# Contraction without GpSimd, its running sums one channel late on VectorE, and input statistics in 256-token chunks

**Profile.** How to read it: one execution, slowest core, us unless ns; L and a number is a source line. 1 busy time by engine, 2 the same in 40 slices (tenths; PEclk the granted TensorE clock), 3 DMA queues, 4 the chain that set the end, 5 groups by cost and what they waited for, 6 DMA issues and landing times. The chain is left out here.

```text
span 3149.4 us, 41753 instructions
## 1 busy us (share of the span) xinstructions
PE 2514.5 (80%) x12694; PEld 1856.9 (59%) x12694; DVE 2261.2 (72%) x3681; ACT 1341.8 (43%) x1714; POOL 1327.1 (42%) x1106
## 2 busy tenths in 40 slices
PE   0006999999999979999899997398988898789776
PEld 0004666666666657777777776165655665488664
DVE  7887888888888758888888887576766676416444
ACT  0005888888888855555555554022212222100000
POOL 1007888888888613333333333144444444400000
PEclk9999999999999989999999999699999999859998
DMA  8756888888888666666666664699999999868999
GB/s 357 305 218 243 318 316 313 316 313 309 312 310 311 264 242 249 248 252 249 240 242 249 249 251 168 236 377 371 377 384 379 365 384 393 297 193 330 417 419 407
DMA packets 248407, 958.49 MB, mean 304 GB/s; under 512 B 31218, under 2 KB 31730, under 8 KB 245875
## 3 DMA queue, kind: packets, MB, share of 16 engines
q1 hardware_dynamic: 213936, 885.64, 74.2%
q10 hardware_dynamic: 34370, 71.54, 5.9%
HBM read 549.22 MB, written 407.90 MB: 304 GB/s over the span
## 5 line engine op out<-in xcount | busy, mean ns | idle before, releaser
L806 POOL TENSOR_TENSOR ct_total_sq<-ct_total_sq,ct_o_sq 128x2048 f32<-128x2048 f32 x64 | 306.2, 4784 | 527.0 <-ACT ct_o_sq L790 527.0
L756 PE MATMUL ct_acc_ps<-ct_l_hi,ct_r_hi 128*128 128x512 f32 x1024 | 412.5, 403 | 100.9 <-DVE ct_r_lo L825 80.3
L1072 POOL TENSOR_TENSOR fi_square_sum<-fi_square_sum,fi_square 128x1024 f32<-128x1024 f32 x128 | 302.6, 2364 | 424.5 <-ACT fi_square L1043 424.5
L631 DVE SCALAR_TENSOR_TENSOR pj_lr<-pj_v_ps,layer_b_val,pj_sig 128x1024 f32<-128x1024 f32 x256 | 328.7, 1284 | 166.7 <-ACT pj_sig L568 164.6
L819 DVE SCALAR_TENSOR_TENSOR ct_l_lo<-ct_l,layer_mask_sq,ct_l_hi 128x512 fp32r<-128x512 f32 x256 | 304.4, 1247 | 151.5 <-ACT ct_l_hi L770 151.5
L757 PE MATMUL ct_acc_ps<-ct_l_lo,ct_r_hi 128*128 128x512 f32 x1024 | 405.6, 396 | 0.0
L758 PE MATMUL ct_acc_ps<-ct_l_hi,ct_r_lo 128*128 128x512 f32 x1024 | 405.6, 396 | 0.0
L1043 ACT ACTIVATE fi_square<-fi_x 128x1024 f32<-128x1024 f32 x128 | 135.4, 1058 | 597.9 <-DVE fi_x L1100 588.3
L469 POOL TENSOR_TENSOR pj_x<-pj_x,layer_gn_shift 128x512 f32<-128x512 f32 x256 | 331.0, 1294 | 29.9 <-DVE pj_x L597 29.9
L999 PE MATMUL fi_y_ps<-fi_scaled,layer_w_bd 128*128 128x512 f32 x512 | 278.6, 627 | 71.6 <-DVE fi_scaled L1083 71.4
L1083 DVE TENSOR_TENSOR fi_scaled<-fi_m,fi_s_ps 128x512 f32<-128x512 f32 x256 | 174.3, 681 | 198.1 <-DMA fi_m<-mixed_d 191.7
(11 more groups left out here) (176 smaller groups left out, 4863.6 us busy)
## 6 DMA issues: line engine op xcount, KB each, us to landing
lr_d<-pj_lr SPq DMA_DIRECT2D x128, 1024.0 KB, 5.7
pr_x<-in_x SPq DMA_DIRECT2D x16, 4096.0 KB, 12.5
pj_x<-in_x SPq DMA_DIRECT2D x32, 2048.0 KB, 12.1
gate_d<-pj_gout SPq DMA_DIRECT2D x128, 512.0 KB, 6.7
ct_l<-lr_d SPq DMA_DIRECT2D x64, 1024.0 KB, 7.0
ct_r<-lr_d SPq DMA_DIRECT2D x64, 1024.0 KB, 9.0
mixed_d<-ct_o SPq DMA_DIRECT2D x64, 1024.0 KB, 4.9
fi_m<-mixed_d SPq DMA_DIRECT2D x128, 512.0 KB, 14.3
```

What stands on the lines that cost most here:

```text
L631: dve.scalar_tensor_tensor(out=out[:, :, RG * (m % 2):RG * (m % 2) + RG], in0=v_ps[:, :].rearrange("p (q i) -> p q i", i=RG), scalar=keep. ...
L756: pe.matmul(bank, high, l_hi[b][:, :, k, :], start=(k == 0), stop=False)
L806: pool.tensor_tensor(total_sq[:, :, :, :], total_sq[:, :, :, :], om_sq[:, :, :, :], ALU.add).then_inc(total_sq_done, 1)
L1072: pool.tensor_tensor(square_sum[:, :, :], square_sum[:, :, :], square[:, :, :], ALU.add).then_inc(sum_done, 1)
```

**Starting point.**

- time, median of 3 runs: 3149.94 us (3147.69 to 3150.25)
- the profiled execution's own time: 3151.15 us
- its span: 3149.4 us
- mean granted TensorE clock (1 is 2.4 GHz): 0.958
- busy: TensorE, VectorE: 2514.5 us, 2261.2 us
- busy: ScalarE, GpSimd: 1341.8 us, 1327.1 us
- statistics, from the start to the end of the last `bn_stats`: 213.4 us
- first and last product of the contraction start at: 1139.5 us, about 1955 us

**Task.**

```python
x: (1, 512, 512, 64) f32
def layer0(x):                       # x + _L0_conv_ref(_gn(x), ...)
    xn = _ln(_gn(x), norm_w, norm_b) # _gn: 32 groups of 2 channels over all 512*512 tokens
    m = sequence_mask
    mask = (m[:, :, None] * m[:, None, :])[..., None]
    left  = (xn @ left_w + left_b) * mask * sigmoid(xn @ lgate_w + lgate_b)
    right = (xn @ right_w + right_b) * mask * sigmoid(xn @ rgate_w + rgate_b)
    gate  = sigmoid(xn @ ogate_w + ogate_b)
    out = einsum('bkjd,bkid->bijd', left, right)   # 64 channels, each 512x512x512
    out = _ln(out, onorm_w, onorm_b) @ out_w + out_b
    return x + out * gate
# layer 1: x + ifft2(12x12 modes of fft2(_gn(x)), mixed by w)
```

**Patch.** In `contract`, GpSimd only clears the totals. VectorE does both running sums, those of channel n - 1 while TensorE works on channel n; it copies out one bank and ScalarE three; ScalarE squares channel n - 1 ahead of its copies of channel n. In `prepare`, a chunk is 256 tokens a partition (8 MB, loaded in two halves, in the projection's block layout); the second of the two buffers is the projection's ring of four blocks, and the last chunk is the first 8 MB of x, so the ring holds the projection's first four blocks when the statistics end. The first and last chunks are taken in halves. The `bn_aggr` merge becomes weighted sums over all groups at once. The setup of the weights stands after two of eight chunks, before after eight of sixteen.

```diff
-STATS_T = 128
+STATS_T = 256
+STATS_ORDER = list(range(1, NCHUNK)) + [0]
 # prepare
-        xc = [t.sb(f"x{b}", [P, STATS_T, C]) for b in range(2)]
+        spare = t.sb("spare", [P, STATS_T, C])
+        xc = [spare[:, :, :], keep.ring[:, :, :, :, :].rearrange("p k g t c -> p (k g t) c")]
...
+            for i, n in enumerate(STATS_ORDER):
+                if i >= 2:
+                    sp.wait_ge(chunk_done, i - 1)
+                for h in range(2):
...
+                    sp.dma_start(half.rearrange("p (g t) c -> p g (t c)", t=WS),
+                                 x_v[n][:, rows * h:rows * h + rows, :]).then_inc(x_loaded[i % 2][h], DMA)
...
+                    for g in range(G):
+                        last = dve.bn_stats(stats[:, g, at:at + 6], xc[b][:, :, CG * g:CG * g + CG])
...
-            for g in range(G):
-                last = dve.bn_aggr(part[:, g, :], stats[:, g, :, :].rearrange("p n s -> p (n s)"))
...
+                dve.tensor_reduce(halves_sum[:, :], values[:, :, 0:2 * SPLIT], AX.X, ALU.add)
+                link(dve.tensor_reduce(wholes_sum[:, :], values[:, :, 2 * SPLIT:2 * SLOTS], AX.X, ALU.add))
...
 # project
-            for k in range(RING):
-                load(k, k)
...
-                    dve.wait_ge(x_loaded[m // UB % RING], DMA * k + DMA)
+                    at_least(dve, x_loaded[m // UB % RING], DMA * k)
 # contract, ScalarE
+            def square(n, b):
+                act.wait_ge(out_dve, n + 1)
+                act.wait_ge(out_act, 3 * n + 3)
+                if not is_zero(n):
+                    act.wait_ge(total_sq_done, n)
+                act.activation(om_sq[:, :, :, :], om[b][:, :, :, :], ACT.Square).then_inc(squared, 1)
             def body(n, b, j):
                 if has_next(n):
                     high(n + 1, 1 - b, j + b)
+                if not is_zero(n):
+                    square(n - 1, 1 - b)
...
-                for i in (1, 3):
+                for i in range(1, WT):
 # contract, GpSimd
-                pool.tensor_tensor(total_sq[:, :, :, :], total_sq[:, :, :, :], om_sq[:, :, :, :],
-                                   ALU.add).then_inc(total_sq_done, 1)
 # contract, VectorE
             def body(n, b, j):
-                if has_next(n):
-                    low(n + 1, 1 - b, j + b)
+                if not is_zero(n):
+                    add_total(n - 1, 1 - b)
...
-                for i in (0, 2):
-                    dve.wait_ge(summed, WT * n + i + 1)
-                    dve.tensor_copy(om[b][:, :, i, :], acc[b][i].rearrange("p (e j) -> p e j", e=2)).then_inc(out_dve, 1)
...
+                dve.wait_ge(summed, WT * n + 1)
+                dve.tensor_copy(om[b][:, :, 0, :], acc[b][0].rearrange("p (e j) -> p e j", e=2)).then_inc(out_dve, 1)
+                if has_next(n):
+                    low(n + 1, 1 - b, j + b)
                 if not is_zero(n):
...
-                dve.tensor_tensor(total[:, :, :, :], total[:, :, :, :], om[b][:, :, :, :],
-                                  ALU.add).then_inc(total_done, 1)
+                    add_square(n - 1)
```

More of the change, by code:

```diff
@@ L29 @@
 DMA = 16
-STATS_T = 128
+STATS_T = 256
 NCHUNK = TOK // (P * STATS_T)
+STATS_ORDER = list(range(1, NCHUNK)) + [0]
+SPLIT = 4
+SLOTS = SPLIT + NCHUNK - 2
 RG = 4
@@ L124, in prepare @@
         t = Tools(nc, ctx, "pr")
-        xc = [t.sb(f"x{b}", [P, STATS_T, C]) for b in range(2)]
-        stats = t.sb("stats", [P, G, NCHUNK, 6])
-        part = t.sb("part", [P, G, 2])
+        spare = t.sb("spare", [P, STATS_T, C])
+        xc = [spare[:, :, :], keep.ring[:, :, :, :, :].rearrange("p k g t c -> p (k g t) c")]
+        stats = t.sb("stats", [P, G, 6 * SLOTS])
+        dev = t.sb("dev", [P, G, 2 * SLOTS])
+        dev_sq = t.sb("dev_sq", [P, G, 2 * SLOTS])
+        halves_sum = t.sb("halves_sum", [P, G])
+        wholes_sum = t.sb("wholes_sum", [P, G])
+        inner_sum = t.sb("inner_sum", [P, G])
+        total = t.sb("total", [P, G])
         mean0 = t.sb("mean0", [P, G])
         var0 = t.sb("var0", [P, G])
-        dev = t.sb("dev", [P, G])
-        sq = t.sb("sq", [P, G])
-        spread = t.sb("spread", [P, G])
         ones = t.sb("ones", [P, P])
         mean_ps = t.ps("mean", [P, 256])
-        x_loaded = [t.sem(f"x_loaded{b}") for b in range(2)]
+        x_loaded = [[t.sem(f"x_loaded{b}{h}") for h in range(2)] for b in range(2)]
         ones_set = t.sem("ones_set")
@@ L140, in prepare @@
         spread_ready = t.sem("spread_ready")
-        x_v = x.rearrange("a h w c -> (a h w c)").rearrange("(n p t c) -> n p t c", p=P, t=STATS_T, c=C)
+        x_v = x.rearrange("a h w c -> (a h w c)").rearrange("(n g p f) -> n p g f", n=NCHUNK, p=P, f=WS * C)
         names = ["left", "lgate", "right", "rgate", "ogate"]
@@ L213, in _ @@
         def _(sp):
[L214 to L219, removed]
+            for i, n in enumerate(STATS_ORDER):
+                if i >= 2:
+                    sp.wait_ge(chunk_done, i - 1)
+                for h in range(2):
+                    half = xc[i % 2][:, STATS_T // 2 * h:STATS_T // 2 * h + STATS_T // 2, :]
+                    rows = GROUPS // NCHUNK // 2
+                    sp.dma_start(half.rearrange("p (g t) c -> p g (t c)", t=WS),
+                                 x_v[n][:, rows * h:rows * h + rows, :]).then_inc(x_loaded[i % 2][h], DMA)
         @block.gpsimd
@@ L256, in _ @@
             pe.wait_ge(spread_ready, 1)
-            pe.matmul(mean_ps[:, 0:G], ones[:, :], dev[:, :], start=True, stop=True).then_inc(mean_ready, 1)
+            pe.matmul(mean_ps[:, 0:G], ones[:, :], total[:, :], start=True, stop=True).then_inc(mean_ready, 1)
             pe.wait_ge(spread_ready, 2)
-            pe.matmul(mean_ps[:, G:2 * G], ones[:, :], spread[:, :], start=True, stop=True).then_inc(var_ready, 1)
+            pe.matmul(mean_ps[:, G:2 * G], ones[:, :], total[:, :], start=True, stop=True).then_inc(var_ready, 1)
         @block.vector
@@ L263, in _, with statistics @@
             link = chained(dve, step)
-            def statistics(n, b, j):
-                dve.wait_ge(x_loaded[b], DMA * j + DMA)
-                for g in range(G):
-                    last = dve.bn_stats(stats[:, g, n, :], xc[b][:, :, CG * g:CG * g + CG])
-                last.then_inc(chunk_done, 1)
[L271 to L277, removed]
+            def statistics(i):
+                b, done = i % 2, DMA * (i // 2) + DMA
+                if i in (0, NCHUNK - 1):
+                    for h in range(2):
+                        dve.wait_ge(x_loaded[b][h], done)
+                        at = 6 * (h if i == 0 else 2 + h)
+                        tok = slice(STATS_T // 2 * h, STATS_T // 2 * h + STATS_T // 2)
+                        for g in range(G):
+                            last = dve.bn_stats(stats[:, g, at:at + 6], xc[b][:, tok, CG * g:CG * g + CG])
+                else:
+                    for h in range(2):
+                        dve.wait_ge(x_loaded[b][h], done)
+                    at = 6 * (SPLIT + i - 1)
+                    for g in range(G):
+                        last = dve.bn_stats(stats[:, g, at:at + 6], xc[b][:, :, CG * g:CG * g + CG])
+                last.then_inc(chunk_done, 1)
+            for i in range(2):
+                statistics(i)
             dve.wait_ge(loaded, DMA * len(loads))
@@ L312, in _ @@
                 dve.tensor_scalar(keep.mask_row[:, :, k, :], by_parity, maskf_col[:, k:k + 1], None, ALU.mult)
-            chunks(NCHUNK // 4, NCHUNK // 2)
+            for i in range(2, NCHUNK):
+                statistics(i)
             dve.wait_ge(chunk_done, NCHUNK)
-            for g in range(G):
-                last = dve.bn_aggr(part[:, g, :], stats[:, g, :, :].rearrange("p n s -> p (n s)"))
-            link(last)
-            dve.tensor_copy(dev[:, :], part[:, :, 0]).then_inc(spread_ready, 1)
@@ L319, in _, with weighted_sum @@
-            dve.wait_ge(mean_ready, 1)
[L320 to L323, removed]
+            means = stats[:, :, 1:6 * SLOTS:3]
+            inner = stats[:, :, 2:6 * SLOTS:3]
+            def weighted_sum(values):
+                dve.tensor_reduce(halves_sum[:, :], values[:, :, 0:2 * SPLIT], AX.X, ALU.add)
+                link(dve.tensor_reduce(wholes_sum[:, :], values[:, :, 2 * SPLIT:2 * SLOTS], AX.X, ALU.add))
+                return dve.scalar_tensor_tensor(out=total[:, :], in0=wholes_sum[:, :], scalar=2.0, in1=halves_sum[:, :],
+                                                op0=ALU.mult, op1=ALU.add)
@@ new lines, in _ @@
+            weighted_sum(means).then_inc(spread_ready, 1)
+            dve.tensor_reduce(inner_sum[:, :], inner, AX.X, ALU.add)
+            dve.wait_ge(mean_ready, 1)
+            link(dve.tensor_scalar(mean0[:, :], mean_ps[:, 0:G], 1.0 / (2 * STATS_T * NCHUNK // P), None, ALU.mult))
+            link(dve.tensor_tensor(dev[:, :, :], means, mean0[:, :].unsqueeze(2).to_broadcast([P, G, 2 * SLOTS]), ALU.subtract))
```

(67 more changed lines are left out.)

**Estimate beforehand.** The prediction took TensorE, waiting in the contraction for VectorE's late r_lo, to set the pace once VectorE was freed from GpSimd; 3150 - 95 (contraction) - 30 (front) = 3025 us, between 2998 and 3062.

**Outcome.** Change in run time: -3.2%.

The changed kernel takes 3051.39 us (median of 4 runs, 3044.36 to 3055.53); the kernel before took 3150.1 us beside it. The ratio is 0.9681, with a 95% interval of 0.9669 to 0.9693. The profiled execution took 3050.38 us, its span is 3048.6 us, and its mean granted clock is 0.950, before 0.958.

What follows compares the result with a forecast made beforehand.

Steps and rivals of the forecast that it cites:

- 95 us in the contraction: Contraction: with GpSimd's addition gone and sums one channel late, TensorE sets the pace; 64 x 1.5 = 95 us saved.
- 30 us at the front: Front: merge of 14.4 us shrinks to a few, 7.6 us wait goes, larger chunks give 10; together about 30 us.
- the late sums: Contraction: with sums one channel late, r_lo no longer follows the previous channel's sum, done about 2 us before TensorE wants it.
- the statistics, counted at 10: Front: larger chunks shorten VectorE's 168 us and some of its 32 us waiting; loads bound it, so 10 us.
- The step that failed: Final sum: 3150 - 95 - 30 = 3025 us, with no term for the projection.
- The way to a slower kernel that was named: Contraction: long first l_lo pass not GpSimd's doing; channels take 13.2 us, the whole about 3155 us; chance of slower 0.03.

**Why the prediction was right, and what it missed.**

The prediction was 3025 us and named two gains: 95 us in the contraction, by freeing VectorE from GpSimd so that TensorE sets the pace, and 30 us at the front.

**Main cause.** The kernel is faster because GpSimd no longer adds the squares while VectorE makes l_lo, the remainder of the left operand, in four passes a channel. With that addition moved to VectorE alone, in the old order and with nothing else of the change, the kernel took 3054.16 us, 0.9689 of the kernel before (0.9671 to 0.9707); the whole change gives 0.9681. With GpSimd's addition put back into the changed kernel it took 3146.4 us (0.9982). So this one move is enough, and without it some 5 us of gain are left, about what the front gained (25.0 us) less what the projection lost (21.0 us).

**Why that set the pace.** Before, the channels came every 12.77 us, while TensorE's 48 products need 11.2 us. A ring of two engines took those 12.77 us: VectorE's l_lo (4.74 us), r_lo, the remainder of the right operand (2.2), and copies (1.3), then ScalarE's square (1.8) and l_hi (2.5), the rounded left operand, on which the next l_lo waits; the handing over takes the remaining 0.2. GpSimd's 4.79 us addition began with the end of the square, and the first l_lo pass, begun while it ran, took 2.82 us instead of about 0.7 and ended just after it. Less 2.1 us the ring is about 10.7 us, under TensorE's 11.2, and TensorE was then busy 200.00 us of 200. In the trace before, the links from the square to l_lo are these (start us, duration us, and in brackets the engine's idle time and what ended it):

```profile
1498.69 1.92 ACT L790 ACTIVATE ct_o_sq<-ct_o 128x2048 f32<-128x2048 f32 x1 [1.66 <-DVE ct_o L839]
...
1500.52 2.55 ACT L770 ACTIVATE ct_l_hi<-ct_l,layer_mask_sq 128x512 fp32r<-128x512 f32 x4
...
1503.21 4.81 DVE L819 SCALAR_TENSOR_TENSOR ct_l_lo<-ct_l,layer_mask_sq,ct_l_hi 128x512 fp32r<-128x512 f32 x4 [2.23 <-ACT ct_l_hi L770]
```

The term of 95 us in the prediction measured 96.9 us. Its own figures give 12.77 less 11.2, or 1.57 us a channel and 100 us over 64 channels; it took 1.5.

The Trainium skill, page "SBUF — State Buffer", section "SBUF: two separate sides", says that VectorE and GpSimd share a port pair as an exclusive lock, which an operation of VectorE with two SBUF inputs and one of GpSimd that reads SBUF hold for the whole instruction. The traces agree that each engine can hold the other: the first l_lo ended 0.55 us after GpSimd did, and with the addition put back into the new order GpSimd's own instruction took 6.95 us instead of 4.58 while r_lo kept its 2.28 us. By the recorded starts r_lo came 0.21 us after GpSimd there, so the rows don't settle which of the two took the lock first.

**What the prediction had too much.** It said that r_lo is late also because VectorE starts it only after the sum of the channel before, and took the late sums as part of the cure. But in the trace before, VectorE idled 2.23 us behind that sum until ScalarE's l_hi was there, so the sum held nothing up. The late sums were not needed: in the old order without GpSimd, r_lo ended 0.87 us before TensorE's next channel, in the whole change 2.62 us (the forecast was about 2), and the contraction took 718.4 and 718.7 us. Nor do they protect from GpSimd: with its addition put back into the new order the contraction took 814.5 us.

**The front.** Forecast about 30 us, measured 25.0: 6.7 us from the statistics, 10.7 from the merge, 7.6 from the wait for the first blocks. The term that was too large is the statistics, counted at 10: `bn_stats` got shorter with larger chunks (168.4 to 156.5 us busy), but the wait for loads grew from 32.5 to 37.9 us.

**The step that failed.** The prediction added the front's gain to the end as if the projection between them were left alone. It grew by 21.0 us, because the new statistics code, written out where the old one was a loop, is longer and moved the start of the projection's loop on VectorE from 914 to 947 instructions into that engine's program. There each of four jumps back left VectorE idle for 4.8 to 5.6 us with nothing to wait for. At the first of them TensorE then paused 4.05 us, and over the ten microseconds around its restart its granted clock was 0.66, part of them at 1.2 GHz. With 60 tiny instructions put ahead of the statistics, the changed kernel took 3034.07 us and the stretches were gone; with 33 ahead, which puts the old kernel's loop at the same place, the kernel before took 3175.3 us (1.0076 of its own time) and had them. With the 5 us at the front, and less the 2 us by which the contraction beat its term, that is 24 of the 26 us between forecast and result; the rest is within the spread of the runs. The result lies inside the stated range of 2998 to 3062 us because the range was wide enough, not because this loss was allowed for.

The Trainium skill, page "Runtime: NRT & Kernel Launch", section "Instruction fetch mechanics", says that an engine holds two blocks of 256 instructions, and that a jump to one that isn't held must fetch it first. This loop has 305 instructions, so by that rule it fits or not according to where it starts. The traces agree as far as they show it: the instruction queue moved 41 and 40 packets in the runs without stretches and 60 in each run with them. Where exactly the blocks end is not visible and was not tried, so that fetching is the reason is argued; that the place of the loop is the cause is shown.

**The other side.** The way to a slower kernel that was named, that the long first pass might not be GpSimd's doing, did not come: without GpSimd beside them the four passes took 2.73 us. Its price was also added up wrongly: 13.2 us a channel against 12.77 is 28 us more over 64 channels, which with 30 us off at the front gives about 3148 us, not 3155.

**What to carry to other kernels.**

An engine that is idle most of the time can still set the pace: look at the first instruction of each group, not the mean, and compare its end with the end of whatever GpSimd does beside it. Where a loop's jump back shows idle time that nothing ended, shift the engine's code by some dozens of cheap instructions in a gap and measure again. A change of code ahead of a loop can cost more than it saves, without touching the loop.

**What was not expected of the hardware.**

- A jump back of a 305-instruction loop on VectorE cost about 5 us at one place in the program and nothing that shows at two others, 33 instructions before and 60 behind it.
- GpSimd and VectorE holding each other made a pattern over four channels: three at 11.2 us, then one of 17.6 us (51.2 us less 33.6), in which TensorE's pause of 3.5 us is followed by six microseconds at a granted clock of 0.50, which is 1.2 GHz.
